# VectorE forms half of the weights at the points -2 and +2 that TensorE formed by multiplying, and the start of the first quad is put in another order

### What does this kernel compute?

```python
h = relu(bn1(conv1d(xc, conv1_w, 0)))
h = bn2(conv1d(h, conv2_w, 8))            # 17 taps, 128 x 128 channels
x_conv = transpose(relu(h + xc))
s = x @ w_se.T + b_se
A = exp(-|s_n - s_m|^2)
x_nmp = A @ relu(x @ w_msg.T + b_msg)
gi = concat(x_conv, x_nmp) @ w_ih.T + b_ih
gh = x @ w_hh.T + b_hh
r, z = sigmoid(gi_r + gh_r), sigmoid(gi_z + gh_z)
x = layernorm(x + (1 - z) * tanh(gi_n + r * gh_n) + z * x)
h = (1 + eps) * x + adj @ x
out = layernorm(x + relu(h @ W1 + b1) @ W2 + b2)
```

### What does the change do?

VectorE forms the weights at -2 and +2 for groups 0 and 1 from the natural taps, in tiles that are free at that time (`z_t`, `ghn`), ahead of the first input transform. TensorE turns these four blocks as wave 3 and takes the products of wave 4 directly behind, ahead of all products of the first quad. ScalarE copies waves 2 and 3 ahead of the first rounding of the transformed input and wave 4 behind `whole_x(1)`. VectorE splits wave 4 ahead of forming the weights at -1/2 and +1/2, and the sums of the first pair of points (`conv_sum(0, 0)`) go behind the split of wave 6. TensorE takes the products at +2 of the first quad ahead of wave 5.

```diff
--- before.py
+++ after.py
@@ -195,6 +195,9 @@
         r_t = sb("r_t", [P, T])
         z_t = sb("z_t", [P, T])
         ghn = sb("ghn", [P, T])
+
+        u_double, parts_double = ([tile[:, k * T // 2:(k + 1) * T // 2].rearrange("o (i g) -> o i g", g=2)
+                                   for k in range(2)] for tile in (z_t, ghn))
 
         u = n_t = d = r_t
         yT = sb("yT", [P, T])
@@ -249,6 +252,7 @@
         setup_done = sem("setup_done")
         mix_ready = sem("mix_ready")
         tap_terms = sem("tap_terms")
+        u_double_ready = sem("u_double_ready")
         u_ready = sem("u_ready")
         w_turned = sem("w_turned")
         w_hi_ready = sem("w_hi_ready")
@@ -919,17 +923,17 @@
             act.wait_ge(msgse_turned, 1)
             act.activation(msgse[:, 0:P + 3], ps[:, GZ, 0:P + 3], ACT.Copy).then_inc(msgse_ready, 1)
             act.activation(cols[:, BN2:VECS], ps[:, GZ, SW:SW + VECS - BN2], ACT.Copy).then_inc(cols_ready, 1)
+            copy_wave(2)
+            copy_wave(3)
             v_first(0, 0)
-            copy_wave(2)
             whole_x(1)
-            copy_wave(3)
+            copy_wave(4)
             shift_x(0)
             shift_x(1)
             v_first(0, 1)
             relu_msg(0)
             copy_x(2)
             copy_minus(0, 0)
-            copy_wave(4)
             copy_rows(0)
             first_conv_out(2)
             v_first(0, 2)
@@ -1299,6 +1303,16 @@
             dve.tensor_tensor(u_unit[0], parts_unit[0], parts_unit[1], ALU.subtract).then_inc(u_ready, 1)
             split_x(1)
             dve.tensor_tensor(u_unit[1], parts_unit[0], parts_unit[1], ALU.add).then_inc(u_ready, 1)
+
+            two_groups = taps[:, :, 0:2]
+            dve.scalar_tensor_tensor(parts_double[0], two_groups[:, :, :, 2], 4.0, two_groups[:, :, :, 0],
+                                     ALU.mult, ALU.add)
+            dve.scalar_tensor_tensor(parts_double[1], two_groups[:, :, :, 3], 4.0, two_groups[:, :, :, 1],
+                                     ALU.mult, ALU.add).then_inc(tap_terms, 1)
+            dve.wait_ge(tap_terms, 2)
+            for k, alpha in enumerate((-2.0, 2.0)):
+                ins = dve.scalar_tensor_tensor(u_double[k], parts_double[1], alpha, parts_double[0], ALU.mult, ALU.add)
+            ins.then_inc(u_double_ready, 1)
             v_unit_first(0)
             v_unit_last(0)
             split_wave(0)
@@ -1311,17 +1325,16 @@
             split_wave(3)
             v_second(0, 1)
             split_x(2)
+            split_wave(4)
             dve.scalar_tensor_tensor(parts_half[0], taps[:, :, :, 2], 0.25, taps[:, :, :, 0], ALU.mult, ALU.add)
             dve.scalar_tensor_tensor(parts_half[1], taps[:, :, :, 3], 0.25, taps[:, :, :, 1],
                                      ALU.mult, ALU.add).then_inc(tap_terms, 1)
             conv_pair(0, 0)
-            split_wave(4)
-            dve.wait_ge(tap_terms, 2)
+            dve.wait_ge(tap_terms, 3)
             for k, alpha in enumerate((-0.5, 0.5)):
                 ins = dve.scalar_tensor_tensor(u_half[k], parts_half[1], alpha, parts_half[0], ALU.mult, ALU.add)
             ins.then_inc(u_ready, 1)
             v_other(0, 2)
-            conv_sum(0, 0)
             message_out(1)
             v_second(0, 2)
             split_wave(5)
@@ -1345,6 +1358,7 @@
                     v_differences(1)
                 if i == 0:
                     split_wave(6)
+                    conv_sum(0, 0)
                     conv_pair(0, 1)
                     split_wave(7)
                 if i == 0:
@@ -1589,6 +1603,8 @@
                         natural = conv2_nat[:, :, 4 * (block_ - INF_TAPS) + 3]
                     elif UNIT <= block_ < UNIT + 8:
                         natural = u_unit[(block_ - UNIT) // 4][:, :, (block_ - UNIT) % 4]
+                    elif DOUBLE <= block_ < DOUBLE + 4:
+                        natural = u_double[(block_ - DOUBLE) % 2][:, :, (block_ - DOUBLE) // 2]
                     elif HALVED <= block_ < HALVED + 8:
                         natural = u_half[(block_ - HALVED) % 2][:, :, (block_ - HALVED) // 2]
                     else:
@@ -1858,19 +1874,21 @@
                 .then_inc(msgse_turned, 1)
             pe.wait_ge(u_ready, 2)
             turn_wave(2)
+            pe.wait_ge(u_double_ready, 1)
+            pe.wait_ge(xT_ready, 1)
+            turn_wave(3)
             pe.wait_ge(mix_ready, 1)
-            pe.wait_ge(xT_ready, 1)
-            mix_wave(3, (0, 1))
+            pe.wait_ge(cols_ready, 1)
+            mix_wave(4, (2, 3))
             point_minus(0, 0)
             messages(0)
             turn_x(2)
             point_plus(0, 0)
-            pe.wait_ge(cols_ready, 1)
-            mix_wave(4, (2, 3))
             turn_lr(0)
             first_conv(2)
             messages(1)
             point_minus(0, 1)
+            point_plus(0, 1)
             pe.wait_ge(u_ready, 3)
             pe.wait_ge(w_split, 5)
             turn_wave(5)
@@ -1883,7 +1901,8 @@
                 if direct(i) is not None:
                     last_tap(direct(i), 0)
                 if even:
-                    point_plus(q, 1)
+                    if i >= 2:
+                        point_plus(q, 1)
                 elif ahead is not None:
                     point_minus(ahead, 0)
                 if i == 1:
```

### Where does the old version spend its time?

The page is one execution under the profiler, slowest core; times in us unless marked ns, Lnnn a source line. Parts: engine busy times, 40 slices in busy tenths (PEclk is TensorE's granted clock), DMA queues, the critical chain, the costliest instruction groups (busy, mean ns, idle before and its releaser), DMA issues.

```text
span 398.4 us, 7049 instructions
## 1 busy us (share of the span) xinstructions
PE 380.7 (96%) x2296; PEld 329.7 (83%) x2296; DVE 354.8 (89%) x744; ACT 277.8 (70%) x554; POOL 193.9 (49%) x364
## 2 busy tenths in 40 slices
PE   7999998999999999999999999999999999999984
PEld 6898887898888888888889888888889887878753
DVE  6889989899989998999989998999989997895885
ACT  2656465677877788777887788877887777757263
POOL 6372034382635627382645727282644726281624
PEclk9999999999999999999999999999999999999998
DMA  8922121120404021220403012303002020000001
GB/s 226 230 35 41 41 48 33 27 54 27 81 26 81 26 40 42 48 60 29 80 28 79 28 30 51 80 2 78 3 26 56 26 54 0 28 0 29 0 27 53
DMA packets 66442, 19.46 MB, mean 49 GB/s; under 512 B 59700, under 2 KB 66247, under 8 KB 66279
## 3 DMA queue, kind: packets, MB, share of 16 engines
q1 hardware_dynamic: 66110, 17.77, 19.2%
q10 hardware_dynamic: 168, 1.12, 0.8%
q0 software_dynamic: 128, 0.13, 0.5%
HBM read 14.82 MB, written 4.19 MB: 48 GB/s over the span
## 4 chain that ended last, share of the span: by engine, by line
DVE 45%; PE 32%; issue 10%; ACT 7%; POOL 3%; DMA 1%; SPq 1%; DVEq 0%; ACTq 0%
PE ps L1525 5%; PE ps L1745 5%; PE ps L1527 5%; PE ps L1526 5%; DVE yc L1155 5%; DVE st L1247 3%; DVE yT L1240 2%; DVE r_t L1238 2%; POOL rstd L615 2%; DVE g L1104 2%; DVE st L1253 2%; DVE r_t L1230 2%; DVE r_t L1233 2%; ACT x L869 2%; DVE amask_lo L1213 2%
## 5 line engine op out<-in xcount | busy, mean ns | idle before, releaser
L1525 PE MATMUL ps<-v_hi,w_hi 128*128 128x256 f32 x236 | 72.9, 309 | 1.5 <-DVE w_lo L1080 0.6
L1526 PE MATMUL ps<-v_lo,w_hi 128*128 128x256 f32 x236 | 67.3, 285 | 0.0
L1527 PE MATMUL ps<-v_hi,w_lo 128*128 128x256 f32 x236 | 67.2, 285 | 0.0
L666 POOL TENSOR_TENSOR r_t<-xT,r_t 128x512 f32<-128x512 f32 x15 | 19.2, 1281 | 92.4 <-ACT r_t L846 92.4
L1525 PEld LDWEIGHTS ps<-v_hi,w_hi 128*128 128x128 f32 x236 | 44.5, 188 | 4.1 <-DVE w_lo L1080 1.2
L1526 PEld LDWEIGHTS ps<-v_lo,w_hi 128*128 128x128 f32 x236 | 44.5, 188 | 1.2
L1527 PEld LDWEIGHTS ps<-v_hi,w_lo 128*128 128x128 f32 x236 | 44.6, 189 | 0.0
L622 POOL TENSOR_TENSOR late<-x,b_row 128x512 f32<-128x512 f32 x14 | 18.2, 1298 | 36.1 <-DVE v_t L1093 36.1
L628 POOL TENSOR_TENSOR adjT<-adjT,diag 128x512 f32<-128x512 f32 x16 | 20.8, 1300 | 28.5 <-DVE yT L1240 28.5
L1155 DVE SCALAR_TENSOR_TENSOR yc<-m_pm,ls,yc 128x512 f32<-128x512 f32 x48 | 34.6, 762 | 0.0
L1745 PE MATMUL ps<-adjT,x 128*128 128x256 f32 x128 | 31.1, 385 | 3.1 <-ACT x L869 1.6
(11 more groups left out here) (233 smaller groups left out, 1191.4 us busy)
## 6 DMA issues: line engine op xcount, KB each, us to landing
adj_sq<-in_adj_dram SPq DMA_DIRECT2D x64, 128.0 KB, 2.8
out_dram<-late SPq DMA_DIRECT2D x15, 256.0 KB, 2.1
x_in<-in_x_dram SPq DMA_DIRECT2D x48, 64.0 KB, 2.4
late<-in_L_gnn_conv_w_dram ACTq DMA_DIRECT2D x1, 1088.0 KB, 5.4
x_in<-in_x_dram SPq DMA_DIRECT2D x4, 256.0 KB, 5.7
ih_nat<-in_L_gnn_w_ih_dram SPq DMA_DIRECT2D x1, 384.0 KB, 4.0
gin<-in_L_gnn_W_dram SPq DMA_DIRECT2D x2, 128.0 KB, 3.5
out_dram<-late SPq DMA_DIRECT2D x2, 128.0 KB, 2.1
```

Source lines behind the costliest of these rows:

```text
L1525: pe.matmul(dst, w_hi[:, block_, :], moving_hi, start=start, stop=False)
L1526: pe.matmul(dst, w_hi[:, block_, :], moving_lo, start=False, stop=False)
L1527: return pe.matmul(dst, w_lo[:, block_, :], moving_hi, start=False, stop=stop)
```

### What were the times without the change?

| | before |
|---|---|
| median of 3 runs | 400.62 us (400.19 to 401.86) |
| profiled execution, its own time | 400.23 us |
| span of the profile | 398.4 us |
| TensorE (PE) matmul busy | 380.7 us, 96% |
| VectorE (DVE) busy | 354.8 us, 89% |
| ScalarE (ACT) busy | 277.8 us, 70% |
| GpSimd (POOL) busy | 193.9 us, 49% |
| chain that ended last | DVE 45%, PE 32%, issue 10%, ACT 7%, POOL 3% |

### What did the forecast say?

VectorE was taken to set the end from 34 us; its 2.0 us of new work, against 1.55 us idle and 0.72 us won back, left it 0 to 0.5 us earlier at 45 us: 400.3 us, between 399.1 and 401.4.

### What happened to the run time?

About level: a run takes 0.27% more time than it did.

The changed kernel takes 401.97 us (median of 20 runs, 401.17 to 403.71), the kernel before 400.88 us in as many (399.78 to 402.12). The ratio is 1.0027, with a 95% interval of 1.0015 to 1.0039: slower by about 1.1 us, and 0.6 us beyond the upper end of the forecast range. The profiled execution took 401.42 us with a span of 399.4 us. A single execution varies by about 1 us, so medians carry the verdict, and traces tell where the time lies.

What follows compares the result with a forecast made beforehand.

Steps and rivals of the forecast that it cites:

- TensorE's saving would not reach the end: First 45 us: some 3.1 us of TensorE's work goes away, but from 34 us VectorE sets the end.
- The forecast had said 2.2: Before the turning of the distance rows: of 3.7 us won on TensorE, about 2.2 turn into a wait for GpSimd.
- forecast 22.9: Behind the products at +1, TensorE reaches the turning of the distance rows at about 22.9 us.
- not 25.1: GpSimd finishes the distance rows at about 25.1 us, before the change at 24.6 us.
- VectorE would pass 45 us 0 to 0.5 us earlier: End of the changed stretch: VectorE is 0 to 0.5 us earlier than before, shifting the rest of the kernel by that.
- the forecast had 2.0: Ahead of the input transform: VectorE's two strided sums and two results take 2.0 us, partly in 1.55 us of idle time.
- winning back the 0.72 us: At wave 4: VectorE no longer waits 0.72 us, which gives back its delay of about 0.5 us.
- costing TensorE's lead alone: Ahead of the gate weights' split: sums of 1.41 us shrink TensorE's lead to a few tenths at the gates.
- The other side that the forecast named: Waves 5 and 6 copied early, VectorE loses about 2.5 us of waits less 0.5: 398.6 us; over 0.5% faster had chance 0.07.

### Why was the prediction wrong?

The prediction was 400.3 us, between 399.1 and 401.4: no change to speak of, with a lean to faster. The kernel took 401.97 us, 1.1 us more than before (ratio 1.0027, 1.0015 to 1.0039). VectorE's work at the start is measured here over one stretch, from the rest of the second pair's input (`x_lo`) at 10 us to the first rest of the messages' product (`xn_lo`) at 45 us: 34.46 us before and 34.75 after.

**That TensorE's saving would not reach the end: right.** The weights that TensorE now only turns, and no longer forms by products, save about 3.1 us of its work, and 2.6 us of that came out as waits in the trace (3.33 us from 24 to 38 us, before 0.70). GpSimd's distance rows set the first of them, 1.14 us. The forecast had said 2.2; TensorE came to it later than was said (23.5 us, forecast 22.9), and the rows were done at 24.6 us and not 25.1, their last operation taking 0.36 us and not 1.24. VectorE's splits, the subtractions that give the rests of the weights, set the largest other wait, 1.01 us.

**That VectorE would pass 45 us 0 to 0.5 us earlier: wrong, and this is the step that failed.** Over the stretch it took 0.29 us more. Its new operations cost what was said, 1.86 us from 11.94 to 13.80 us where the forecast had 2.0. The error was in the waits. The forecast counted on winning back the 0.72 us for which VectorE had waited ahead of the rests of the fourth wave of weights, and that wait did go. The new place of the sums of the first pair of points (1.41 us, moved behind the split of the sixth wave) it took as costing TensorE's lead alone and VectorE nothing. But the sums had been covering a wait: without them VectorE comes to that split earlier, waits 0.93 us for ScalarE (before 0.55), and does the sums afterwards. Moving the sums alone in the kernel before made the stretch 0.67 us longer and the kernel slower by 0.6 us (401.71 against 401.13, ratio 1.0013, 1.0002 to 1.0025). Putting them into the wait in the changed kernel brought the stretch to 33.96 us in its trace, 0.79 less, and 0.50 below before. So at full clock the rest of the change is worth half a microsecond in these traces, and the place of the sums takes more than that away. The times don't bear this out by themselves: that kernel took 402.64 us, and with the sums put back to their old place the changed kernel took 402.11 us, no less than with the change as it stands. In the trace with the sums put back TensorE, which is ahead, waits 1.63 us for the second message sum, its clock is then at half for 3.4 us, and the stretch is 35.01 us. Only with TensorE's waits filled by useless transposes does the place of the sums show in the times of the changed kernel: 400.37 us with them in the wait (ratio to before 0.9995), 402.92 with them behind it (1.0042), which is more than the 0.79 us. The other side that the forecast named was a faster one, 398.6 us, in which nearly all of VectorE's waits vanish; it named no way to a slower one. A smaller term that was left out: one of VectorE's strided sums took 1.61 us beside an operation of GpSimd, before 1.11.

**A term that was missing: a stop far behind.** In the traces of all eight kernels with VectorE's four added instructions one gate operation at about 255 us starts 0.35 us late, and in the two without it doesn't; the four instructions with their waits and counts, on two columns each and with nothing else changed, were enough for it (the step from one pair's state to the next takes 22.12 us, before 21.76). In the times of that kernel nothing shows (ratio 1.0003, 0.9986 to 1.0021). A row of the profile shows that instructions come in by DMA. Of that the Trainium skill, "Runtime: NRT & Kernel Launch", section "Instruction fetch mechanics", says that they are refilled in blocks, and that this is mostly hidden. No row here ties the stop to such a block.

**The sum.** With the sums in the wait 0.50 us less, their place 0.79 more, the stop 0.35 more: 0.64 us, and the spans, from the first instruction to the last, grew by 0.67 us on average (399.87 against 399.20). The other 0.35 us lies outside the span (2.22 against 1.87 us). So the main cause of the measured outcome is that VectorE sets this stage and gained nothing: the work taken off TensorE was off the path, and the half microsecond won in VectorE's waits was spent by the sums behind a wait, 0.79 us, and by the stop, 0.35 us. That VectorE gained nothing is shown; that just these parts make up the 0.67 us is an estimate from single traces, between which the collisions of GpSimd and VectorE alone differ by 0.43 us. The last part, outside the span, has no explanation. It is neither the new semaphore nor the added instructions, since the kernel before with both and nothing else spends 1.84 us there, and it went back to 1.86 and 1.87 us in the two kernels whose TensorE waits were filled.

**What was missing altogether: the clock.** Waits of TensorE are a risk here. In the trace of the changed order with one semaphore less, after waits of 0.30, 0.27 and 1.00 us, its granted clock fell to the lower of its two levels, 1.2 GHz, from 35.6 to 38.9 us, and the stretch took 35.57 us and not 34.75. The Trainium skill, "TensorE: Matmul & The Clock Gate", section "What's actually happening", says that the clock follows how busy the engine has been of late, by a count that runs free of the kernel's start. The traces agree: the falls at the start follow waits, and the same order of work has one in one trace and not in the other. In the change itself it showed less: mean clocks under 0.9935 came up in 6 of 20 executions, before in 7 of 77 over all sets. The other 14 have spans of 399.79 us on average, and those of before over this mark, in the set with 28, 399.12: the same 0.67 us apart, so low clocks, as far as the mean shows them, don't make the change's own excess. They weigh more in the experiments. With the sums in the wait the trace at full clock was the better one, yet the median was 402.64 us, with low clocks in 8 of 12. With 22 useless transposes in the waits none was low and the kernel took 400.37 us, before 400.43 (ratio 0.9995, 0.998 to 1.001). And with half of the weights at -2 and +2 formed by VectorE but TensorE's products for the other half left in their old place, TensorE stood still for 2.66 us, the products behind that ran at half the clock, and the kernel took 404.46 us, 3.3 more than before; part of that is an earlier fall, which another kernel's trace has too and which went with 0.7 us more there. In the changed kernel the products for the other half fill this place, and its trace has the full clock there.

**What stays open.** The changed kernel with filled waits and the sums left behind took 402.92 us (ratio 1.0042, 1.0026 to 1.0058), 1.7 us more than before. Its trace is longer than that of before by 0.34 us in the first stretch, by the stop of 0.35 us, and by one collision more of 0.43 us between GpSimd and VectorE (two against one), about 1.1 us together. The rest isn't explained. How much of the change's own 1.1 us the clock made isn't settled either, since the mean clock of an execution doesn't tell a fall at the start from one in the last 4 us, behind TensorE's work, which the traces of before and after both have. Nor is it shown why the changed kernel with the sums in their old place isn't faster: one trace has a fall of the clock, and the times of its executions with higher mean clocks are no better.

### What carries over to other kernels?

Work taken off an engine that is nearly full is worth nothing where another sets the stage, and the freed time isn't harmless: here it turned into waits of TensorE, behind which the clock fell in some executions. Before an operation is moved on the engine that sets the stage, ask which wait it now covers; moved from ahead of a wait to behind it, operations of 1.41 us cost 0.67 and 0.79 us here. Effects of a quarter of a per cent need many executions and several traces: here one clean trace of the order with the sums in the wait hid that 8 of its 12 executions had a low clock.

### What did the runs show that was not expected?

- Useless transposes on TensorE made a kernel faster, 402.64 to 400.37 us (ratios to before 1.0045 and 0.9995), while the useful work beside them stayed the same.
- Four added instructions on VectorE at 12 us brought a stop of 0.46 us at 255 us, in the traces of all eight kernels that had them.
- The same GpSimd operation on 12 columns, at the same place of the work, took 0.61 us in one trace and 2.74 us in another, and the VectorE pair of sums behind it 1.40 and 1.88 us.
- TensorE's clock is at half in the last 3 to 4 us of the traces of before and after, where it costs nothing, and from 11 to 15 us in two others, ahead of all that was changed.
